# Encoder attention: the value product of a key tile moves in front of the next tile's third exponent bank

## The chip, the cores and the metric

One core of a Trainium2 chip runs the whole program. The metric is device microseconds of that core, from the first to the last instruction with what the launch adds around them; lower is better. Three runs of the kernel before are known, and a fourth execution was recorded by the hardware profiler.

## The reference

Eight batches hold 1444 context tokens and 100 query tokens, both of width 128. An encoder layer (16 heads of 8 columns) runs on the context, a decoder layer with self and cross attention on the queries, and a last sparse attention over the top ten rows follows. The change touches the encoder's attention, and the loop that computes its queries, keys and values:

```python
q = (xq @ wq.T + bq); k = (xkv @ wk.T + bk); v = (xkv @ wv.T + bv)   # heads of 8 columns
scores = jnp.einsum('bhqd,bhkd->bhqk', q, k) / jnp.sqrt(hd)
scores = scores + bias[None]                                          # relative position, 1444 x 1444 per head
attn = jax.nn.softmax(scores, axis=-1)
out = jnp.einsum('bhqk,bhkd->bhqd', attn, v)
```

## The kernel before, in words

**Phase 1** (`norm_and_project_phase`) normalises the context and projects it. On TensorE the batches 0 to 6 are a hardware loop (line 234, `hinted_loop`): `norm(b + 1)`, `project(b)`, `spread_deviation(b + 1)`; the register holds b, and each wait compares a semaphore with a value that a register instruction works out. VectorE's side of the same loop is already written out.

**Attention** (`attention_phase`) takes 16 heads times 8 batches = 128 units. The 1444 keys of a unit are 12 tiles of 121 (the last has 113), numbered t = 0 to 11. Each of the four 32-row strips of a tile is a matmul of its own in its own columns of the array, so four matmuls run side by side, and the trace shows them as "x4" or "x8". Per tile and unit TensorE issues six blocks, which this text calls by short names:

- **E0, E1, E2** (`exponents`, lines 734 to 749): logits of the tile's keys against the three thirds of the queries (482, 482, 480 columns), one PSUM bank each of `b_ps` (L745). Where the third lies within 126 positions of the tile, up to four matmuls with `ident3` add the band of the bias (L748). A bank may be written when ScalarE has read the same bank of the tile before (semaphore `exp_out`).
- **A0, A1** (`first_pass`, L730): the scores of a later unit, six tiles ahead, in halves of 722 queries, for the row maximum that VectorE takes (L679). There is one set of two banks per half: A1 of a tile waits until VectorE has read A1 of the tile before.
- **M** (`multiply`, L759): value product of a tile, fp32, `o_ps` += values x probs. It waits until ScalarE has written all three thirds of that tile's `probs`. M of tile 0 also waits for `padded` and for `copied`: the result of the unit before must have left `o_ps`.

The order is fixed in `unit` by the loops over t and c: E0 A0 E1 A1 E2 M, with M of the tile before (t - 1). In tile 0 the last block is `finish`: M of the unit before's tile 11, then a wait of TensorE's own sequencer until that product is complete (`multiplied`), and a mark for the loads (`unit_done`).

**ScalarE** (line 819) works through E0, E1, E2 of each tile in order, exp from PSUM to `probs`. After the three of tile 0 of unit u it copies the result of unit u - 1 out of `o_ps` (`copy_result`, L825), which sets `copied`; then come the tiles 1 to 11. `probs` has two slots, tile t uses slot t % 2, and ScalarE enters a slot when M has read it (`multiplied`).

Four units form the body of TensorE's attention loop (`hinted_loop`, line 797), 31 times round; the first and last units are written out. So 127 units begin with the `finish` of the one before.

Of the kernel before, what the change touches and what calls it, by code (L numbers as in the profile page):

```python
# [4 lines left out]
B, T, Q, D, H, HD = 8, 1444, 100, 128, 16, 8  # L5
# [47 lines left out]
def hinted_loop(nc, eng, start, end):  # L53

    return nc.Fori(start, end, engines=[eng.engine], hint_back_edge=True)
# [10 lines left out]
def done(n):  # L66

    return n + 1 + NC


def slot_free(n):

    return n + 1


def bank_free(n):

    return n + NC
# [6 lines left out]
def norm_and_project_phase(nc, m):  # L85
# [5 lines left out]
    with ctx:  # L91
# [98 lines left out]
        @block.tensor  # L190
        def _(pe):
            for s in (mean, var, q_mm, k_mm, v_mm, spread):
                pe.sem_inc(s, NC)

            def norm(b):
                for c in range(NC):
                    n, w = b * NC + c, CW[c]
                    pe.wait_ge(x_in[c], 16 * b + 16)
                    pe.wait_ge(centred, bank_free(n))
                    nc.tensor.matmul(mean_ps[:, 0:w], m.mean_w[:, :], x[:, c, 0:w], start=True, stop=True).then_inc(mean, 1)  # L200
                for c in range(NC):
                    n, w = b * NC + c, CW[c]
                    pe.wait_ge(squared, done(n))
                    if c == 0:
                        pe.wait_ge(dev, b + 1)
                    nc.tensor.matmul(var_ps[SUB * c:SUB * c + SUB, 0:CH], m.mean_w[:, 0:SUB], sq[:, c, 0:CH], start=True, stop=True).then_inc(var, 1)

            def spread_deviation(b):
                pe.wait_ge(recip, b + 2)
                for c in range(NC):  # L210
                    n, w = b * NC + c, CW[c]
                    pe.wait_ge(scaled, slot_free(n))
                    nc.tensor.matmul(r_ps[:, c, 0:w], pick[SUB * c:SUB * c + SUB, :], sd[SUB * c:SUB * c + SUB, 0:w], start=True, stop=True).then_inc(spread, 1)

            def project(b):
                for c in range(NC):
                    n, w = b * NC + c, CW[c]
                    pe.wait_ge(normed, done(n))
                    pe.wait_ge(q_out, bank_free(n))
                    nc.tensor.matmul(q_ps[:, 0:w], m.weight("e_q"), xn[:, c, 0:w], start=True, stop=True).then_inc(q_mm, 1)  # L220
                    pe.wait_ge(k_out, bank_free(n))
                    nc.tensor.matmul(k_ps[:, 0:w], m.weight("e_k"), xn[:, c, 0:w], start=True, stop=True).then_inc(k_mm, 1)
                    pe.wait_ge(v_out, bank_free(n))
                    for t in range(4):
                        rows = min(KT, w - KT * t)
                        last = nc.tensor.matmul(v_ps[0:rows, D * t:D * t + D], xn[:, c, KT * t:KT * t + rows], m.weight("e_v"), start=True, stop=True)
                    last.then_inc(v_mm, 1)

            pe.wait_ge(s_first, 16 * (3 + len(ROWV)))
            pe.wait_ge(picked, 2 + NC)  # L230
            norm(0)
            spread_deviation(0)
            pe.wait_ge(s_weights, 16)
            with hinted_loop(nc, pe, 0, B - 1) as b:
                norm(b + 1)
                project(b)
                spread_deviation(b + 1)
            project(B - 1)
# [207 lines left out]
SLOTS = 4  # L446
# [8 lines left out]
NE = len(QS)  # L455
# [13 lines left out]
def rows_of(t):  # L469
    return KT if t < NT - 1 else LAST  # L470


def strips_of(rows):

    return [(SUB * i, min(SUB, rows - SUB * i)) for i in range(4)]


def attention_phase(nc, m):
# [4 lines left out]
    with ctx:  # L483
# [234 lines left out]
        @block.tensor  # L718
        def _(pe):
            pe.sem_inc(multiplied, 2)  # L720
            pe.sem_inc(unit_done, SLOTS)
            pe.wait_ge(constants_in, 16 * (2 * SLOTS + 1))

            def first_pass(v, j, t, half):

                rows = rows_of(t)
                pe.wait_ge(maxed, v * NA + NH * t + half + 1)
                for c in range(2):
                    for p, w in strips_of(rows):
                        last = nc.tensor.matmul(a_ps[p:p + w, 2 * half + c, 0:KC], queries[j][0:A_ROWS, KT * t + p:KT * t + p + w],  # L730
                                                keys[j][0:A_ROWS, HALF * half + KC * c:HALF * half + KC * c + KC], start=True, stop=True)
                last.then_inc(scored, 1)

            def exponents(u, j, t, c):

                rows = rows_of(t)
                near = []
                for i, (p, w) in enumerate(strips_of(rows)):
                    lo = KT * t + p - HALO
                    a, z = max(lo, QS[c]), min(lo + BW, QS[c] + QL[c])  # L740
                    if a < z:
                        near.append((i, p, w, a, z, a - lo))
                pe.wait_ge(exp_out, u * (NE * NT) + NE * t + c + 1)
                for i, (p, w) in enumerate(strips_of(rows)):
                    last = nc.tensor.matmul(b_ps[p:p + w, c, 0:QL[c]], keys[j][0:ROWS, KT * t + p:KT * t + p + w], queries[j][0:ROWS, QS[c]:QS[c] + QL[c]],  # L745
                                            start=True, stop=all(x[0] != i for x in near), skip_group_check=True)
                for i, p, w, a, z, w0 in near:
                    last = nc.tensor.matmul(b_ps[p:p + w, c, a - QS[c]:z - QS[c]], ident3[:, 0:w], band[j][:, i, w0:w0 + z - a], start=False, stop=True, skip_group_check=True)  # L748
                last.then_inc(exps_in, 1)

            def multiply(u, j, t):

                rows = rows_of(t)
                pe.wait_ge(exp_out, u * (NE * NT) + NE * t + 2 * NE)
                if t == 0:
                    pe.wait_ge(padded, u + 1)
                    pe.wait_ge(copied, u + 1)
                for q in range(NQ):
                    last = nc.tensor.matmul(o_ps[32 * q:32 * q + 32, 0:QC], values[j][0:rows, t, :], probs[0:rows, t % 2, QC * q:QC * q + QC],  # L759
                                            start=(t == 0), stop=(t == NT - 1))  # L760
                last.then_inc(multiplied, 1)

            def unit(v, jv, with_b=True, with_last=True, with_next=True, with_a=True):

                u, j = v - 1, (jv - 1) % SLOTS
                if with_b:
                    pe.wait_ge(shift_in[j], (u - j) * (16 // SLOTS) + 16)
                for t in range(NT):
                    later = t + A_AHEAD >= NT
                    va, ja, ta = v + later, (jv + later) % SLOTS, (t + A_AHEAD) % NT  # L770
                    ahead = with_next if later else with_a
                    if ahead and ta == 0:
                        pe.wait_ge(loaded[ja], (va - ja) * (LOADS * 16 // SLOTS) + LOADS * 16)
                    for c in range(NE):
                        if with_b:
                            exponents(u, j, t, c)
                        if ahead and c < NH:
                            first_pass(va, ja, ta, c)
                    if with_b:
                        if t > 0:  # L780
                            multiply(u, j, t - 1)
                        elif with_last:
                            finish(u - 1, (j - 1) % SLOTS)

            def finish(u, j):

                multiply(u, j, NT - 1)
                pe.wait_ge(multiplied, u * NT + NT + 2)
                pe.sem_inc(unit_done, 1)  # L789

            pe.wait_ge(loaded[0], LOADS * 16)
            for t in range(A_AHEAD):
                for half in range(NH):
                    first_pass(0, 0, t, half)
            unit(0, 0, with_b=False)
            unit(1, 1, with_last=False)
            with hinted_loop(nc, pe, 0, (NU - 4) // SLOTS) as it:
                for k in range(SLOTS):
                    unit(it * SLOTS + 2 + k, (2 + k) % SLOTS)
            unit(NU - 2, (NU - 2) % SLOTS)  # L800
            unit(NU - 1, (NU - 1) % SLOTS, with_next=False)
            unit(NU, NU % SLOTS, with_next=False, with_a=False)
            finish(NU - 1, (NU - 1) % SLOTS)
# [1384 lines left out]
```

## Time and profile before

| what | value |
|---|---|
| median of 3 runs | 4908.56 us (4901.74 to 4912.13) |
| profiled execution, its own time | 4894.44 us |
| its span, first to last instruction | 4892.8 us |
| busy in the span | PE 89%, DVE 72%, ACT 62%, PEld 48%, POOL 28% |
| mean granted TensorE clock | 0.934 |
| copies of a unit's result (L825), first to last | 353.8 to 3636.0 us, 128 of them |

The profiled execution stands 14.12 us under the median of the runs. PE is TensorE's matmuls, PEld its weight loads, DVE is VectorE, ACT is ScalarE, POOL is GpSimd. The busy shares are means over stages; attention holds the longest, and there the timeline shows block after block. The chain that ended last, which the page prints, covers the decoder's end only, so it says nothing on attention. In a timeline row the first number is the start, the second how long the merged group lasted; an idle time stands in brackets with the engine that ended it. The end of a matmul is modelled, so the lengths of blocks are read from the start of one to the start of the next.

### The profile page before, as it was taken

The page shows a single profiled execution, that of the slowest core. Times are in us where ns is not written, and L with a number is a line of the kernel's source. Part 1 is how long each engine was busy: PE and PEld are TensorE (multiplying, and loading weights), DVE is VectorE, ACT ScalarE, POOL GpSimd, SP SyncE. Part 2 cuts the span into 40 slices and gives each one's busy share as a digit, 9 for nine tenths or more (in the row PEclk, how much of TensorE's full clock was granted, in tenths as well). Part 3 has the DMA queues.
Part 4 walks back from the last instruction along what each step waited for, and adds up shares of the span by engine and source line. Part 5 has one row for each costly group of instructions (what it writes and reads, how often), then busy time and mean ns, then how long its engine had stood idle before and what let it go on. Part 6 is the DMA issues. An engine that isn't in the chain of part 4 may idle for free. (4 is left out here: it accounts for less than half of the span.)

```text
span 4892.8 us, 187135 instructions
## 1 busy us (share of the span) xinstructions
PE 4356.9 (89%) x70882; PEld 2370.5 (48%) x70882; DVE 3544.1 (72%) x7484; ACT 3036.7 (62%) x5455; POOL 1352.8 (28%) x2290
## 2 busy tenths in 40 slices
PE   5669999999999999999999999999978886799968
PEld 1225555555555555555555555555533434534436
DVE  6668888888888888888888888888852224577522
ACT  2337777777777777777777777777764342134422
POOL 5643232332323323233232322323212222300000
PEclk7769999999999999999999999999989997689978
DMA  4631111111111111111111111111113232201012
GB/s 138 160 80 46 41 40 49 37 44 46 41 45 39 46 44 37 49 38 42 43 44 40 40 49 35 45 44 40 35 41 109 86 110 65 56 14 39 21 40 65
DMA packets 204001, 259.91 MB, mean 53 GB/s; under 512 B 121003, under 2 KB 162011, under 8 KB 203090
## 3 DMA queue, kind: packets, MB, share of 16 engines
q0 software_dynamic: 91136, 145.97, 11.7%
q1 hardware_dynamic: 112082, 102.51, 7.8%
q8 instruction: 612, 10.03, 0.8%
q14 instruction: 171, 1.40, 0.1%
HBM read 183.82 MB, written 61.86 MB: 50 GB/s over the span
## 5 line engine op out<-in xcount | busy, mean ns | idle before, releaser
L679 DVE CUSTOM_DVE_ANT_0 a_ps<-a_ps,strip 121x722 f32<-121x722 f32 (+1 forms) x3072 | 2747.1, 931 | 484.9 <-PE a_ps L730 369.2
L819 ACT ACTIVATE probs<-b_ps 121x482 f32<-121x482 f32 (+3 forms) x4608 | 2477.6, 571 | 806.7 <-PE b_ps L748 480.9
L745 PE MATMUL b_ps<-queries,keys 111*32 111x482 bf16 (+3 forms) x18432 | 1830.9, 371 | 136.9 <-issue 96.1
L730 PE MATMUL a_ps<-keys,queries 108*32 108x361 bf16 (+1 forms) x24576 | 1568.7, 324 | 56.2 <-DMA v_in<-d_v 30.5
L759 PE MATMUL o_ps<-probs,values 121*32 121x361 f32 x12288 | 1241.6, 470 | 0.4 <-ACT probs L819 0.4
L730 PEld LDWEIGHTS a_ps<-keys,queries 108*32 108x32 bf16 (+1 forms) x24576 | 593.4, 97 | 642.9 <-DVE tops L679 361.8
L745 PEld LDWEIGHTS b_ps<-queries,keys 111*32 111x32 bf16 (+1 forms) x18432 | 560.4, 97 | 618.8 <-ACT probs L819 273.4
L748 PE MATMUL b_ps<-band,ident 96*32 96x284 bf16 (+40 forms) x8704 | 659.3, 248 | 0.0
L562 POOL DMA_DIRECT2D queries<-d_qp x384 | 223.7, 582 | 1336.7 <-PEq L789 1304.6
L759 PEld LDWEIGHTS o_ps<-probs,values 121*32 121x32 f32 x12288 | 384.8, 112 | 172.4 <-issue 1.8
L679 DVE DVE_READ_ACCUMULATOR2_ANT tops<- 121x1 f32 (+1 forms) x3072 | 432.0, 141 | 0.0
L748 PEld LDWEIGHTS b_ps<-band,ident 96*32 96x32 bf16 (+1 forms) x8704 | 294.1, 97 | 176.4 <-issue 112.3
L1644 ACT ACTIVATE x_probs<-x_s_ps 121x800 f32<-121x800 f32 x192 | 160.8, 838 | 236.6 <-PE x_s_ps L1587 236.6
L1542 PE MATMUL x_m_ps<-x_keys,x_qs 32*100 32x481 f32 (+1 forms) x768 | 261.7, 674 | 2.9 <-POOL x_qs L1518 2.0
L578 POOL CAST pieces<-shift 121x12 bf16<-121x12 f32 x128 | 24.8, 194 | 824.4 <-DVE shift L686 824.4
L563 POOL DMA_DIRECT2D keys<-d_kp x384 | 219.9, 573 | 39.0 <-issue 25.1
L1668 DVE TENSOR_REDUCE x_tops<-x_m_ps 100x1 f32<-100x481 f32 x256 | 156.4, 653 | 61.5 <-PE x_m_ps L1542 61.3
L553 POOL TENSOR_SCALAR strip<-strip,edges 121x1331 f32<-121x1331 f32 (+1 forms) x64 | 189.5, 2961 | 17.3 <-POOL strip L553 9.6
L1584 PE MATMUL x_s_ps<-x_qs,x_keys 32*121 32x400 f32 (+1 forms) x768 | 181.1, 548 | 0.0
L1062 DVE SCALAR_TENSOR_TENSOR c_x<-c_f_ps,vec,c_x 128x484 f32<-128x484 f32 (+1 forms) x24 | 17.3, 719 | 161.5 <-PE c_f_ps L980 161.5
L1025 ACT ACTIVATE hid<-c_f_ps,vec 128x484 f32<-128x484 f32 (+1 forms) x96 | 63.5, 661 | 80.2 <-PE c_f_ps L976 74.7
L976 PE MATMUL c_f_ps<-c_xn,w 128*128 128x484 f32 (+1 forms) x192 | 97.7, 647 | 14.4 <-DVE c_xc L1057 14.4
(263 smaller groups left out, 3234.2 us busy)
## 6 DMA issues: line engine op xcount, KB each, us to landing
band<-d_band POOLq DMA_DIRECT2D x128, 213.0 KB, 3.0
queries<-d_qp POOLq DMA_DIRECT2D x384, 67.7 KB, 2.7
keys<-d_kp POOLq DMA_DIRECT2D x384, 67.7 KB, 2.8
strip<-in_line POOLq DMA_DIRECT2D x48, 328.0 KB, 3.8
keys<-d_step POOLq DMA_DIRECT2D x128, 101.5 KB, 3.2
d_att<-result SPq DMA_DIRECT2D x512, 11.3 KB
d_vc<-c_vc SPq DMA_DIRECT2D x24, 257.1 KB
x_vals<-d_vc SPq DMA_DIRECT2D x8, 771.4 KB
```

The source lines that it names most:

```text
L553: nc.gpsimd.tensor_scalar(part, part, edges[p:w, side:side + 1], None, ALU.subtract).then_inc(strip_ready[i], 1)
L562: pool.dma_start(queries[j][24 * s:24 * s + 24, 0:T], src).then_inc(loaded[j], 16)
L563: pool.dma_start(keys[j][24 * s:24 * s + 24, :], m.d_kp[b, :, bass.ds(first, HD), :]).then_inc(loaded[j], 16)
L679: nc.vector.tensor_tensor_reduce(out=block_ps, in0=block_ps, in1=strip[i][0:rows, x0:x0 + HALF].rearrange("p (c x) -> p c x", c=2), scale= ...
L730: last = nc.tensor.matmul(a_ps[p:p + w, 2 * half + c, 0:KC], queries[j][0:A_ROWS, KT * t + p:KT * t + p + w], keys[j][0:A_ROWS, HALF * hal ...
L745: last = nc.tensor.matmul(b_ps[p:p + w, c, 0:QL[c]], keys[j][0:ROWS, KT * t + p:KT * t + p + w], queries[j][0:ROWS, QS[c]:QS[c] + QL[c]], ...
L748: last = nc.tensor.matmul(b_ps[p:p + w, c, a - QS[c]:z - QS[c]], ident3[:, 0:w], band[j][:, i, w0:w0 + z - a], start=False, stop=True, ski ...
L759: last = nc.tensor.matmul(o_ps[32 * q:32 * q + 32, 0:QC], values[j][0:rows, t, :], probs[0:rows, t % 2, QC * q:QC * q + QC], start=(t == 0 ...
L819: nc.scalar.activation(probs[0:rows, t % 2, QS[c]:QS[c] + QL[c]], b_ps[0:rows, c, 0:QL[c]], ACT.Exp).then_inc(exp_out, 1)
L1542: nc.tensor.matmul(m_ps[0:Q, bank, 0:w], qs[v % XSLOTS][32 * g:32 * g + 32, k, :], keys[v % XSLOTS][32 * g:32 * g + 32, lo:lo + w], start= ...
L1584: nc.tensor.matmul(s_ps[0:rows, g, 0:GHEADS * Q], keys[j][32 * g:32 * g + 32, KT * t:KT * t + rows], qs[j][32 * g:32 * g + 32, :, :].rearr ...
L1644: nc.scalar.activation(probs[n % 2][0:rows, 2 * i:2 * i + 2, :], s_ps[0:rows, 2 * i:2 * i + 2, 0:GHEADS * Q], ACT.Exp).then_inc(exp_out, 1)
```

## The change

The value product M of tile t - 1 (in tile 0: `finish`) is issued when the loop over c stands at the third bank, before E2 instead of after it. A tile's blocks are now E0 A0 E1 A1 M E2. And phase 1's loop on TensorE is written out in Python instead of running as a hardware loop. No instruction of arithmetic is added or removed.

```diff
--- before.py
+++ after.py
@@ -231,7 +231,7 @@
             norm(0)
             spread_deviation(0)
             pe.wait_ge(s_weights, 16)
-            with hinted_loop(nc, pe, 0, B - 1) as b:
+            for b in range(B - 1):
                 norm(b + 1)
                 project(b)
                 spread_deviation(b + 1)
@@ -772,15 +772,15 @@
                     if ahead and ta == 0:
                         pe.wait_ge(loaded[ja], (va - ja) * (LOADS * 16 // SLOTS) + LOADS * 16)
                     for c in range(NE):
+                        if with_b and c == NE - 1:
+                            if t > 0:
+                                multiply(u, j, t - 1)
+                            elif with_last:
+                                finish(u - 1, (j - 1) % SLOTS)
                         if with_b:
                             exponents(u, j, t, c)
                         if ahead and c < NH:
                             first_pass(va, ja, ta, c)
-                    if with_b:
-                        if t > 0:
-                            multiply(u, j, t - 1)
-                        elif with_last:
-                            finish(u - 1, (j - 1) % SLOTS)
 
             def finish(u, j):
```

On TensorE, at tile 0 of a unit (a unit of the attention loop's body; `probs0` is the slot of the unit before's tile 11; L754 is the wait of M, L788 the wait of `finish` for its end), before:

```order
L743 REGISTER_ALU
L745 MATMUL b_ps<-queries1,keys1 32x480 x3
L745 MATMUL b_ps<-queries1,keys1 25x480
L754 ISA
L759 MATMUL o_ps<-probs,values0 32x361 x4
L788 ISA
L743 REGISTER_ALU
L745 MATMUL b_ps<-queries1,keys1 32x482 x3
L745 MATMUL b_ps<-queries1,keys1 25x482
L748 MATMUL b_ps<-band1,ident3 32x279
```

Here E2 of tile 0 (480 columns) leads, then come the product, the wait for its end, and E0 of tile 1 (482 columns, with bands). The same place of TensorE's program in the changed kernel:

```order
L754 ISA
L759 MATMUL o_ps<-probs,values0 32x361 x4
L788 ISA
L743 REGISTER_ALU
L745 MATMUL b_ps<-queries1,keys1 32x480 x3
L745 MATMUL b_ps<-queries1,keys1 25x480
L743 REGISTER_ALU
L745 MATMUL b_ps<-queries1,keys1 32x482 x3
L745 MATMUL b_ps<-queries1,keys1 25x482
L748 MATMUL b_ps<-band1,ident3 32x279
```

The product and the wait behind it (L788) now stand between A1 and E2 of tile 0; E0 of tile 1 follows E2 directly.

On TensorE, the end of tile 1 of the same unit and the start of tile 2; the value product is that of tile 0 (`probs1`), which waits for `copied`; before:

```order
L743 REGISTER_ALU
L745 MATMUL b_ps<-queries1,keys1 32x480 x3
L745 MATMUL b_ps<-queries1,keys1 25x480
L759 MATMUL o_ps<-probs,values1 32x361 x4
L743 REGISTER_ALU
L745 MATMUL b_ps<-queries1,keys1 32x482 x3
L745 MATMUL b_ps<-queries1,keys1 25x482
L748 MATMUL b_ps<-band1,ident3 32x284 x3
```

Here E2 of tile 1 stands ahead of the product, and E0 of tile 2 behind it. The same place of TensorE's program in the changed kernel:

```order
L754 REGISTER_ALU
L759 MATMUL o_ps<-probs,values1 32x361 x4
L745 MATMUL b_ps<-queries1,keys1 32x480 x3
L745 MATMUL b_ps<-queries1,keys1 25x480
L743 REGISTER_ALU
L745 MATMUL b_ps<-queries1,keys1 32x482 x3
L745 MATMUL b_ps<-queries1,keys1 25x482
L748 MATMUL b_ps<-band1,ident3 32x284 x3
```

The register instruction that works out the awaited count moved from line 743 to line 754 with the block that now comes first; E2 uses the same count.

On TensorE in phase 1, the head of the loop over batches, as a piece of the difference:

```order
-L234 UNCONDITIONAL_BRANCH
-L234 BRANCH_PREFETCH_HINT
-L234 ISA
-L199 ISA
-L200 MATMUL mean_ps<-x,mean_w 128x484
-L199 REGISTER_ALU
-L200 MATMUL mean_ps<-x,mean_w 128x484
-L199 REGISTER_ALU
+L200 MATMUL mean_ps<-x,mean_w 128x484 x2
 L200 MATMUL mean_ps<-x,mean_w 128x476
```

The branch, its hint and the register instructions are gone; the same matmuls stand there seven times. On VectorE, ScalarE, GpSimd and SyncE the order of instructions is the same as before.

## Rows read from the trace of the kernel before

**Rows 1.** page, section 1, first line: busy us (share of the span) xinstructions

```profile
PE 4356.9 (89%) x70882; PEld 2370.5 (48%) x70882; DVE 3544.1 (72%) x7484; ACT 3036.7 (62%) x5455; POOL 1352.8 (28%) x2290
```

**Rows 2.** two stretches of attention: us, busy per engine (x instructions), PEclk, DMA share, GB/s

```profile
500.00:1500.00 1000.00, 953.77 (x19314) 535.98 (x19310) 861.02 (x1930) 765.82 (x1430) 308.44 (x591) 0.99 0.18 43
...
2500.00:3500.00 1000.00, 951.06 (x19120) 530.63 (x19116) 852.44 (x1911) 759.36 (x1416) 302.22 (x581) 0.98 0.17 41
```

**Rows 3.** timeline, from one M to the next (start us, us, engine, line, instruction)

```profile
1994.77 0.81 PE L759 MATMUL o_ps<-probs,values 121*32 121x361 f32 x8
...
1995.38 0.41 PE L745 MATMUL b_ps<-queries,keys 111*32 111x482 bf16 x4
...
1995.91 1.67 ACT L819 ACTIVATE probs<-b_ps 121x482 f32<-121x482 f32 x3 [0.32 <-PE b_ps L745]
...
1996.75 0.94 PE L759 MATMUL o_ps<-probs,values 121*32 121x361 f32 x8
```

**Rows 4.** timeline, a unit's tiles 0 and 1 at full clock

```profile
1251.94 1.52 ACT L819 ACTIVATE probs<-b_ps 121x482 f32<-121x482 f32 x3 [0.40 <-PE b_ps L748]
...
1252.47 0.38 PE L745 MATMUL b_ps<-queries,keys 111*32 111x480 bf16 x4
...
1252.67 0.79 PE L759 MATMUL o_ps<-probs,values 113*32 113x361 f32 x8
...
1253.53 0.47 ACT L825 ACTIVATE result<-o_ps 128x361 f32<-128x361 f32 x1
...
1253.78 0.39 PE L745 MATMUL b_ps<-queries,keys 111*32 111x482 bf16 x4 [0.32 <-PE o_ps L759]
...
1254.41 1.53 ACT L819 ACTIVATE probs<-b_ps 121x482 f32<-121x482 f32 x3 [0.41 <-PE b_ps L748]
...
1255.14 0.79 PE L759 MATMUL o_ps<-probs,values 121*32 121x361 f32 x8
```

**Rows 5.** page, section 5, ScalarE exponents: xcount | busy us, mean ns | idle before, releaser

```profile
L819 ACT ACTIVATE probs<-b_ps 121x482 f32<-121x482 f32 (+3 forms) x4608 | 2477.6, 571 | 806.7 <-PE b_ps L748 480.9
```

**Rows 6.** line L825, ScalarE copy: duration ns min/median/max, first and last start us

```profile
L825 ACT ACTIVATE result<-o_ps x128: 472/473/494, 353.8 to 3636.0; 128x361 f32<-128x361 f32 x128
```

**Rows 7.** timeline, tile 2 of the same unit, where A1 waits for VectorE

```profile
1256.39 0.39 PE L745 MATMUL b_ps<-queries,keys 111*32 111x482 bf16 x4
...
1256.50 0.14 DVE L679 DVE_READ_ACCUMULATOR2_ANT tops<- 121x1 f32 x1
...
1256.70 0.12 PEld L730 LDWEIGHTS a_ps<-keys,queries 108*32 108x32 bf16 x8 [0.19 <-DVE tops L679]
...
1256.70 0.49 PE L730 MATMUL a_ps<-keys,queries 108*32 108x361 bf16 x8
```

**Rows 8.** timeline, tiles 0 and 1 of a unit behind a back edge

```profile
1176.27 0.68 PE L745 MATMUL b_ps<-queries,keys 111*32 111x480 bf16 x4
...
1176.63 1.51 PE L759 MATMUL o_ps<-probs,values 113*32 113x361 f32 x8
...
1176.98 0.57 ACT L819 ACTIVATE probs<-b_ps 121x480 f32<-121x480 f32 x1 [0.18 <-PE b_ps L745]
...
1178.43 0.59 PE L745 MATMUL b_ps<-queries,keys 111*32 111x482 bf16 x4 [0.28 <-PE o_ps L759]
...
1180.41 0.78 PE L759 MATMUL o_ps<-probs,values 121*32 121x361 f32 x8
```

**Rows 9.** granted clock (PEclk, third number from the end) of a stretch in it

```profile
1176.00:1178.00 2.00, 2.00 (x24) 0.79 (x16) 1.84 (x4) 1.38 (x3) 0.00 (x0) 0.57 0.00 0
```

**Rows 10.** timeline, the attention loop's back edge

```profile
2002.88 0.81 PE L759 MATMUL o_ps<-probs,values 121*32 121x361 f32 x8
...
2007.01 0.59 PE L745 MATMUL b_ps<-queries,keys 111*32 111x482 bf16 x4 [3.33 <-issue]
```

**Rows 11.** timeline, the back edge of the projection loop

```profile
203.24 1.08 PE L213 MATMUL r_ps<-sd,pick 32*128 32x484 f32 x6
...
204.25 1.08 PE L200 MATMUL mean_ps<-x,mean_w 128*128 128x484 f32 x2
```

## The prediction

> **What bounds the kernel now.** The page's first line comes first: TensorE is busy for 89% of the span, VectorE 72%, ScalarE 62% [rows 1]. That is a mean over stages, so the second view cuts two stretches of 1000 us out of attention: TensorE is busy for 951 to 954 us in each, VectorE for 852 to 861, ScalarE for 759 to 766, at a granted clock of 0.98 to 0.99 [rows 2]. TensorE bounds attention, and the blocks' order matters only where it makes TensorE wait. The third view, the timeline, shows a tile: M starts at 1994.77, the next tile's E0 at 1995.38 (so M takes 0.61), the next M at 1996.75; a tile takes 1.98. ScalarE waits 0.32 in it, for E0, which stands behind M [rows 3]. At a unit's start TensorE does stand still: M of the old unit's tile 11 starts at 1252.67, E0 of tile 1 only at 1253.78, 1.11 later, of which M is 0.61; the row shows 0.32 of modelled idle time behind the product, which is the wait of `finish` for its end [rows 4].
>
> **The steady tiles: nothing.** The change moves M by one block. Between A1 of a tile and A0 of the next the same three blocks stand as before (E2, M, E0), so what VectorE gets, and when, does not change, as long as M does not wait. M and E2 wait for the same thing, ScalarE's third exponent of the tile before. What is late next is that exponent: its input, E2, now comes 0.61 later. The new chain from one M to the next is M 0.61, then E2 to the start of its exponent, then the exponent 0.57 [rows 5], then the signal back to TensorE. From a bank's start to its exponent passes 0.53 without bands (1995.38 to 1995.91) [rows 3] and 0.63 with four (1253.78 to 1254.41) [rows 4]. A signal takes 0.06: VectorE ends at 1256.64, the waiting weight load starts at 1256.70 [rows 7]. The sum is 1.77 in tiles 0 to 6 and 1.87 in tiles 7 to 11, where the band lies in E2; the tile takes 1.98. The product arrives 0.11 after its data at worst: I take zero. ScalarE's 0.32 of idle time moves from before the first exponent to before the third, and covers the shift; the cost if that margin fails is the second rival.
>
> **The unit's start: a new wait.** In tile 0 the product stands with the wait for its own end behind it, and E2 of tile 0 now stands behind both. Behind E2, on ScalarE, are queued its exponent and then the copy of the old result, and M of tile 0 (one tile later) waits for that copy. Count from the start of the old unit's last product. Before, the third exponent ended at 1253.46 (1251.94 and 1.52), the copy ran from 1253.53 to 1254.00, 1.33 after the product's start, and M of tile 0 started at 1255.14, at 2.47: the copy was 1.14 early [rows 4]. Now:
>
> - E2 of tile 0 starts at 1.11, where E0 of tile 1 started; its exponent at 1.11 + 0.53 = 1.64.
> - The copy. Three exponents together take 1.52 to 1.53 [rows 4] where one takes 0.57 [rows 5], so one follows another after 0.47 while it is still being written. If the copy follows like that, it starts at 2.11 and with 0.47 [rows 6] ends at 2.58. If it waits for the exponent's end as it seems to in rows 4 (1253.46 to 1253.53, 0.07), it starts at 1.64 + 0.57 + 0.07 = 2.28 and ends at 2.75.
> - M of tile 0 can start 0.06 later, at 2.64 or 2.81. Its place in the order is still 2.47, since the blocks before it are the same ones. It is late by 0.17 or 0.34. In every row TensorE's blocks run in the order of the program, so nothing passes it.
>
> I take 0.17. In rows 4 the copy also waited for the product, so its 0.07 is no measure of what an exponent in front costs. The Trainium skill ("ScalarE: Activation LUTs", section "What ACT_TABLE_LOAD costs") says that back-to-back ACTIVATEs overlap by about 93 ns, whatever the function; by it the copy would follow as the exponents do and the sum keeps 0.17, without it 0.34. No row shows a copy directly behind an exponent that it did not wait for otherwise.
>
> A part is given back. In tile 2, A1 waits for VectorE anyway: E1 starts at 1256.39 and A1's weights at 1256.70 [rows 7], 0.31 for a block that takes 0.20 undisturbed (1252.47 to 1252.67) [rows 4]. What VectorE owes there was begun before the delay, so up to 0.10 may go into that wait. But A0 of tile 2 stands behind the delay, and A1 of tile 3 waits for what VectorE makes after that. I take 0.05 back, of 0 to 0.10. Net 0.12 per unit, between 0.07 and 0.34.
>
> **How often.** 127 units start behind another. 31 of them have the loop's back edge before them, and some of these run at the lower clock: the stretch from 1176 to 1178 was granted 0.57 on the mean, so most of it was spent at the half level, 1.2 GHz [rows 9]. There the product takes so long that the chain fits: 1.80 to the next block, 0.71 from E2 to its exponent, 0.47 and 0.47 and 0.06 make 3.51, where M of tile 0 comes at 3.78 [rows 8]. Those pay nothing. A granted clock of 0.98 to 0.99 [rows 2] is 1 to 2% short, so the half level holds 2 to 4% of the 3282 us between the first and the last copy [rows 6], 66 to 131 us; the stretch in rows 8 lasts about 4 us, so 16 or more. I take 21 of the 31, which leaves 106 (96 to 111). The term is 106 x 0.12 = 12.7 us, between 96 x 0.07 = 6.7 and 111 x 0.34 = 37.7.
>
> **The back edge.** After the loop's last block TensorE stands idle for 3.33 us [rows 10], 31 times. The last block is now E2 instead of M. Before, M started 0.20 behind an E2 without bands (1252.47 to 1252.67) [rows 4]; now E2 starts 0.61 behind M, 0.41 later. If the gap counts from the last block, that is 31 x 0.41 = 12.7 us; if it counts from the branch, nothing, since both blocks wait for the same exponent and the sequencer that may issue one may issue the other. I take 2 us, nearer to nothing for that reason.
>
> **Phase 1** written out: zero. At the loop's end one product group runs from 203.24 for 1.08 us and the next starts at 204.25, before it ends [rows 11]; no time is lost at that edge, and the register instructions lie beside waits for VectorE.
>
> **The sum** is 12.7 + 2, some 15 us on the profiled execution: 4894.44 becomes 4909.4. That execution lies 14.1 us under the median of the runs; on the median 4908.56 + 15 = 4924 us. The bounds give 6.7 and 37.7 + 12.7 = 50.4 us, 4915 to 4959 us.
>
> **The rivals.**
>
> - **Nothing to measure.** The copy's lateness goes wholly into VectorE's wait of tile 2 (0.10) or the chain is some 0.1 shorter than its rows: then 106 x 0.05 + 2 or less, under 8 us, about 4913 us. For it: the lateness of 0.17 is a difference of long sums. Against it: every link has a row, and the copy would have to be ready 0.17 sooner. Chance 0.28.
> - **Every tile pays.** The margin in tiles 7 to 11 is 0.11 us. Before, the product's weights could be loaded while E2 ran, 0.20 [rows 4]; if the product needs more than 0.11 of lead between its signal and its start, each of 5 x 127 = 635 tiles is late by 0.05 to 0.10, 32 to 64 us more: 4955 to 4987 us. Against it: in rows 7 the weights start 0.06 after VectorE's signal and the matmuls with them, so that no lead is needed. Chance 0.14.
> - **Faster, by the projection loop.** If its back edge costs what the attention loop's does, the seven copies save up to 7 x 3.33 = 23 us [rows 10], 4886 us, if the unit's start costs nothing; it decides the sign if an edge costs over 2.1 us (15 / 7). Against it: rows 11 show no gap at that edge. The Trainium skill ("Runtime: NRT & Kernel Launch", section "Instruction fetch mechanics") says that a taken branch whose target is not in the engine's instruction buffer stalls for a fetch, and that kernels therefore prefer full unrolling. The trace agrees for the long loop (3.33 us) and shows no stall for the short one. Chance 0.10.
>
> **How the numbers follow.** My forecast has 0.48. A measurement of this kernel tells about 0.2% from no change, 9.8 us. Slower by more than that: the forecast and the second rival, 0.62. Within it: 0.28. Faster: 0.10. The range reaches down into the no-change case and up into the second rival, 4903 to 4975 us, and leaves out the third rival and the upper end of the second.
>
> **What would show it.** Right: in the profile after, a unit's copy (L825) ends later than M of tile 0 could start, and M of tile 0 stands 2.6 to 2.7 us after the product before it instead of 2.47, with TensorE idle in front and ScalarE's copy as releaser; steady tiles stay at 1.98 with ScalarE's idle time before the third exponent, and phase 1 ends when it did. Wrong: M of tile 0 still at 2.47 (first rival), idle time before M in tiles 8 to 11 (second), or attention starting some 20 us sooner (third).

## The result and the profile after

The changed kernel takes 4801.42 us (median of 4 runs, 4797.62 to 4802.86) beside 4909.08 us of the kernel before on the same chip: a ratio of 0.9782, 95% interval 0.9765 to 0.9799. It is 108 us faster; the prediction was 4924 us, slower, with a range from 4903.

The page and the two stretches of attention, in the changed kernel (columns as in [rows 1] and [rows 2]):

```profile
span 4796.0 us, 187064 instructions
PE 4324.8 (90%) x70882; PEld 2367.5 (49%) x70882; DVE 3543.3 (74%) x7484; ACT 2856.7 (60%) x5455; POOL 1351.4 (28%) x2290
```

```profile
500.00:1500.00 1000.00, 975.72 (x19895) 551.37 (x19895) 886.52 (x1988) 732.59 (x1473) 316.43 (x610) 1.00 0.18 44
2500.00:3500.00 1000.00, 974.29 (x19823) 550.18 (x19819) 883.62 (x1983) 730.12 (x1467) 291.20 (x581) 1.00 0.17 41
```

In 1000 us TensorE now does 19,895 matmuls instead of 19,314, and the granted clock of the stretch is 1.00 instead of 0.99 (0.98 in the second) [rows 2]. ScalarE's copy, one per unit, dates the attention phase:

```profile
L825 ACT ACTIVATE result<-o_ps x128: 467/467/473, 353.9 to 3546.1; 128x361 f32<-128x361 f32 x128
```

The first copy starts at 353.9, as before (353.8), the last at 3546.1 instead of 3636.0 [rows 6]. So phase 1 ends when it did, and 90 of the 97 us between the two spans come out of attention. A full-clock unit start and the tile behind it, TensorE and ScalarE alone, answering to [rows 4] and [rows 3]:

```profile
1307.33 0.78 PE L759 MATMUL o_ps<-probs,values 113*32 113x361 f32 x8
...
1308.43 0.59 PE L745 MATMUL b_ps<-queries,keys 111*32 111x480 bf16 x8 [0.32 <-PE o_ps L759]
...
1308.87 0.57 ACT L819 ACTIVATE probs<-b_ps 121x480 f32<-121x480 f32 x1 [0.86 <-PE b_ps L745]
...
1309.34 0.47 ACT L825 ACTIVATE result<-o_ps 128x361 f32<-128x361 f32 x1
...
1309.91 0.19 PEld L759 LDWEIGHTS o_ps<-probs,values 121*32 121x32 f32 x8 [0.31 <-issue]
1309.95 0.81 PE L759 MATMUL o_ps<-probs,values 121*32 121x361 f32 x8
...
1311.91 0.84 PE L759 MATMUL o_ps<-probs,values 121*32 121x361 f32 x8
```

M of tile 0 stands 2.62 behind the old unit's last product (1307.33 to 1309.95) instead of 2.47: the predicted wait is there. The next M comes 1.96 later, a steady tile as before. So the time was not won here. It was won at the back edge of TensorE's attention loop [rows 10]:

```profile
1958.97 0.78 PE L759 MATMUL o_ps<-probs,values 121*32 121x361 f32 x8
1959.58 0.37 PE L745 MATMUL b_ps<-queries,keys 111*32 111x480 bf16 x4
...
1960.52 0.39 PE L745 MATMUL b_ps<-queries,keys 111*32 111x482 bf16 x4 [0.47 <-issue]
```

The idle time is 0.47 us where it was 3.33. The stretch right behind it (granted clock third from the end, as in [rows 9]) no longer runs at 1.2 GHz; the second row here is the kernel before, behind the edge of [rows 10]:

```profile
1960.00:1962.00 2.00, 1.53 (x40) 1.11 (x36) 1.07 (x3) 1.44 (x3) 0.00 (x0) 1.00 0.04 8
```

```profile
2007.00:2009.00 2.00, 1.99 (x28) 1.39 (x32) 0.40 (x1) 0.72 (x2) 0.00 (x0) 0.50 0.03 8
```

Over attention as a whole the clock records of the kernel before hold 21 stretches at 1.2 GHz (92 us together), all of them at back edges; those of the changed kernel hold one (3.4 us). The ledger of the 89.0 us (TensorE's attention went from 3353.1 to 3264.1 us): the gap at the 30 turns adds up to 91.5 us before and 21.3 after, 70 us less (the 31st turn ends without a jump back and without a gap); the sum of the median tile periods of a unit (from the E0 of one tile to the next) rose from 24.617 to 24.690 us, 9 us for 127 units; some 28 us remain. The lower-clock stretches that are gone are worth more than that: before, the unit behind an edge took 26.79 us on the mean at the 21 edges with such a stretch and 24.91 at the other nine, 39 us in all. So some 11 us were lost again elsewhere: the units that touch no edge took 25.08 us on the mean instead of 24.86, which is more than the medians show, and was not followed up.

What TensorE waits for there is told by its instruction fetches, a queue of their own in the page's section 3, 16 KB a packet (q8). First before, then after:

```profile
q8 instruction: 612, 10.03, 0.8%
```

```profile
q8 instruction: 585, 9.58, 0.9%
```

And the bytes moved around one back edge, in 40 slices of 0.15 us; of the kernel before from 2002 to 2008, of the changed one from 1957 to 1963:

```profile
GB/s 0 0 0 0 0 0 0 0 0 0 0 0 0 0 0 109 0 0 0 0 0 0 0 0 0 0 0 0 0 0 0 0 0 0 0 109 0 0 0 0
```

```profile
GB/s 0 0 58 0 109 0 0 0 0 0 0 0 0 0 0 0 0 0 0 0 0 0 0 0 0 109 0 0 0 0 0 0 0 0 0 0 0 0 0 0
```

Each 109 is one instruction packet (the 58 is another queue's). Before, the packet begins at 2004.3, when the turn's last product had already ended (2003.69), and the next unit begins at 2007.01. After, it begins at 1957.7, ahead of the last block, and the unit begins at 1960.52.

The jump itself has a row: the branch instruction on TensorE's sequencer (PEldq; duration in ns, minimum, median and maximum). The attention loop's before and after, then the projection loop's in the kernel before:

```profile
L797 PEldq COMPARE_BRANCH  x31: 88/3545/3918, 450.0 to 3569.1; - x31
```

```profile
L797 PEldq COMPARE_BRANCH  x31: 88/1423/1680, 449.3 to 3471.8; - x31
```

```profile
L234 PEldq COMPARE_BRANCH  x7: 88/228/261, 48.4 to 229.0; - x7
```

In each loop the shortest is the last, which does not jump. In the attention loop the branch ends 1.35 to 1.52 us behind the end of the fetch, at all 30 measured turns of both kernels, and E0 follows within 0.37 to 0.44. At the median the fetch begins 1.02 us behind the branch's own start before, and 1.21 us ahead of it after. So the idle time is the branch waiting for its target's instructions. In the projection loop, which fetches nothing while it turns, a jump takes 0.23 to 0.26 us.

### The profile page after: what moved, and what is told of

The parts are those of the page before. It is cut to its first block and busy times, and to the rows that moved or that the text cites. A ratio compares the mean times of both kernels' runs of the same rounds, so it can differ in the third digit from the quotient of the medians.

```text
span 4796.0 us, 187064 instructions
## 1 busy us (share of the span) xinstructions
PE 4324.8 (90%) x70882; PEld 2367.5 (49%) x70882; DVE 3543.3 (74%) x7484; ACT 2856.7 (60%) x5455; POOL 1351.4 (28%) x2290
## 5 line engine op out<-in xcount | busy, mean ns | idle before, releaser
L819 ACT ACTIVATE probs<-b_ps 121x482 f32<-121x482 f32 (+3 forms) x4608 | 2325.7, 573 | 920.2 <-PE b_ps L748 492.1
L745 PE MATMUL b_ps<-queries,keys 111*32 111x482 bf16 (+3 forms) x18432 | 1601.7, 367 | 68.2 <-PE o_ps L759 40.3
L759 PE MATMUL o_ps<-probs,values 121*32 121x361 f32 x12288 | 1221.7, 467 | 5.7 <-ACT probs L819 4.4
L748 PE MATMUL b_ps<-band,ident 96*32 96x284 bf16 (+41 forms) x8704 | 662.5, 246 | 0.0
```

Of the source, the lines that this page charges most:

```text
L819: nc.scalar.activation(probs[0:rows, t % 2, QS[c]:QS[c] + QL[c]], b_ps[0:rows, c, 0:QL[c]], ACT.Exp).then_inc(exp_out, 1)
```

## The experiments

**The theories.** *Layout*: writing out the projection loop lengthens TensorE's program ahead of the attention loop by 667 instructions (1814 to 2481 in the trace's records, each turn counted once), so the loop, 4263 instructions long, begins and ends at other places of the 256-instruction blocks in which code is fetched; 667 is 2 x 256 + 155. The Trainium skill ("Runtime: NRT & Kernel Launch", section "Instruction fetch mechanics") gives that block, 16 KiB, and says that a taken branch out of the buffered window stalls for a fetch. The trace agrees: its packets are of 16 KB, and the branch rows above wait for one. *Order*: E2 instead of M as the turn's last block shortens the edge. *Phase 1*: the written-out projection loop saves its own time. In the expectations a gap is what a unit's start behind the edge takes longer than at other units; in the table it is the idle time from the modelled end of the turn's last block to E0.

**1: the first part alone**

```
-            with hinted_loop(nc, pe, 0, B - 1) as b:
+            for b in range(B - 1):
```

> The kernel before with one part of the change alone: the projection loop of TensorE written out, the value product left behind the third exponent bank. Layout theory (the 98 us came from the instruction addresses of the attention loop, which the written-out loop shifts by 667 instructions): fast, about 4792 us, that is the changed kernel less some 9 us for the wait at the start of a unit that is not here; gaps at the back edge of TensorE's attention loop about 0.9 us instead of 3.2, and one or no stretch at the lower clock behind them instead of 21. Order theory (the value product in front shortens the back edge itself): about 4909 us, gaps 3.2 us. Phase-1 theory (the written-out loop saves its time in the projection phase): fast, but attention would begin over 50 us earlier than in the kernel before and its units would still take 26.0 us.

**2: the second part alone**

```
                     for c in range(NE):
+                        if with_b and c == NE - 1:
+                            if t > 0:
+                                multiply(u, j, t - 1)
...
-                    if with_b:
-                        if t > 0:
-                            multiply(u, j, t - 1)
...
```

> The kernel before with the other part of the change alone: the value product moved in front of the third exponent bank, the projection loop kept as a loop. Layout theory: about 4918 us (the 4909 of before and 0.07 to 0.09 us in each of 127 units, about 9 us, for the value product of tile 0 that now waits at the start of a unit); gaps at the back edge stay at about 3.2 us, some 20 stretches at the lower clock. Order theory: about 4801 us, gaps of 0.9 us. Phase-1 theory: about 4918 us.

**3: neither part, the code shifted by 155**

```
+            for _ in range(80):
+                pe.sem_inc(pad, 1)
...
+            for _ in range(75):
+                pe.sem_inc(pad, 1)
             pe.wait_ge(loaded[0], LOADS * 16)
```

> The kernel before, whole, with 155 increments of a semaphore that nobody reads put into TensorE's program ahead of the attention loop (80 at the end of the projection phase, 75 at the start of the attention phase, where TensorE waits for loads anyway), nothing computed differently. They put the attention loop at the same place modulo 256 instructions as in the changed kernel. Layout theory: as the first run, 4790 to 4800 us, gaps of about 0.9 us. Order theory and phase-1 theory: 4909 us or a little more, gaps of 3.2 us.

**4: both parts, the code shifted back** (the same edit of the changed kernel, with 50 and 51)

> The changed kernel with 101 such increments (50 and 51 at the same two places), which put its attention loop where the kernel before has it, modulo 256 instructions. Layout theory: slow again, 4900 to 4920 us, gaps of about 3.2 us and some 20 stretches at the lower clock. Order theory and phase-1 theory: 4801 us or a little more, gaps of 0.9 us.

Measured, with 5 and 6 below: ratio to the kernel before on the same chip; then, over 30 turns, the medians of when the last fetch ahead of E0 began (counted from the end of the turn's last block), of the gap, and of E0 behind that fetch's end; the fetches of a turn; and the lower-clock stretches in attention.

```
kernel                     median us   ratio [95%]              fetch    gap   E0     fetches  low
before (profiled first)                                         +0.14   3.03   1.77     18      21
changed                    4801.42   0.9782 [0.9765, 0.9799]    -2.35   0.74   1.85     17       1
1 loop written out only    4784.65   0.9776 [0.9757, 0.9795]    -2.27   0.65   1.80     17       0
2 move only                4924.83   1.0063 [1.0042, 1.0084]    +0.13   2.97   1.77     18      25
3 before, shift 155        4784.75   0.9778 [0.9758, 0.9797]    -2.03   1.00   1.78     17       0
4 changed, shift 101       4915.48   1.0025 [1.0002, 1.0048]    +0.09   3.08   1.77     18      26
5 before, shift 50         4882.96   0.9968 [0.9952, 0.9984]    -0.12   2.78   1.78     18      18
6 before, shift 100        4961.05   1.0143 [1.0109, 1.0178]    -0.34   2.57   1.79     18      31
```

Four runs settle it for the layout theory. The third run contains no part of the change, only 155 increments that nobody reads, and has the whole gain; the fourth contains the whole change and has lost it. It is not the increments as such: 101, 50 and 100 of them (runs 4 to 6) bring no such gain. The move alone makes the kernel slower and leaves the gap alone. Turn by turn, E0 begins 1.72 to 1.96 us behind the end of that fetch in every kernel of this table, and the branch ends 1.35 to 1.54 us behind it, so the gap is set by when the fetch begins. With 18 fetches a turn it begins 0.65 to 1.02 us (medians) after the branch has started, with 17 it begins 0.90 to 1.21 us before. The edge in the kernel with the loop written out only, with M last in the turn, against the 3.33 of [rows 10]:

```profile
1949.76 0.81 PE L759 MATMUL o_ps<-probs,values 121*32 121x361 f32 x8
1951.01 0.39 PE L745 MATMUL b_ps<-queries,keys 111*32 111x482 bf16 x4 [0.45 <-ACT probs L819]
```

The profile names ScalarE as the one that ended the wait, but there too it is the branch: its row ends at 1950.63, 1.36 us behind the fetch (1949.27), and E0 comes 0.38 later, as at the other edges; the exponent that this E0 needs, the first of tile 11, had ended at 1949.45. The second run's 31 us (20 to 41) are more than the move's tile periods: those sum to 24.704 us a unit, 11 us in all. The gaps are not longer (90.0 us against 91.5); the clock records hold 25 low stretches instead of 21, 113 us instead of 92. What the other 20 us are made of was not separated further.

**5 and 6: between the two placements** (only the second of the two pads of run 3, with 50 and 100)

> The kernel before with 50 unread increments ahead of TensorE's attention loop (all at the start of the attention phase). The first four runs settled that the address decides; this asks how. Gradual theory (the block of instructions at the jump's target is asked for at a fixed place near the loop's end, so each instruction that lies between that place and the jump hides part of the fetch): at 4263 instructions in four units of 25.2 us, 23.6 ns each, 50 instructions take 1.2 us off the gap: 2.0 us instead of 3.2, some 35 us less time for the gaps, and the stretches at the lower clock fewer but not gone: 4840 to 4880 us. Step theory (the loop covers either 17 or 18 blocks, and only the extra block costs): gap 3.2 us and 4909 us, or 0.9 us and 4790 us, nothing between.

> The same with 100 increments. Gradual theory: 2.4 us off the gap of 3.2, so 0.8 us, at or near the floor that 155 increments gave (0.8 to 1.2 us); no stretches at the lower clock behind the gaps; 4785 to 4800 us. Step theory: either of the two levels, 4909 or 4790 us.

Neither theory had this. The fetch moves ahead by only some 0.2 us for 50 instructions, not 1.2, and a turn keeps its 18 fetches; so far it is the step theory. But shift 100 is the slowest kernel of all, though its gap is shorter than before. Its trace shows a second stall behind the edge:

```profile
2034.96 0.84 PE L759 MATMUL o_ps<-probs,values 121*32 121x361 f32 x8
2038.31 0.49 PE L745 MATMUL b_ps<-queries,keys 111*32 111x482 bf16 x4 [2.51 <-issue]
...
2039.70 0.88 PE L730 MATMUL a_ps<-keys,queries 108*32 108x361 bf16 x7
2041.08 0.46 PE L730 MATMUL a_ps<-keys,queries 108*25 108x361 bf16 x1 [0.50 <-issue]
```

The eight matmuls of one A1 are cut into seven and one: the eighth starts at 2041.08, 1.01 us behind the seventh, where neighbours are 0.03 apart. The cut lies 61 recorded instructions behind the loop's first one, in all 30 measured turns; an instruction packet began at 2038.7, 2.4 us before it. I read it as the end of the target's block. By that the loop of the kernel before begins some 161 instructions ahead of its block's end, shift 100 leaves 61, and shift 155 puts the head within 6 recorded instructions of the boundary; from there a turn needs 17 blocks instead of 18. And the clock fell at all 30 measured edges of this kernel; around the one shown,

```profile
2038.00:2046.00 8.00, 6.91 (x79) 3.28 (x81) 2.88 (x7) 3.43 (x7) 0.60 (x1) 0.57 0.05 9
2046.00:2140.00 94.00, 92.60 (x1908) 51.20 (x1904) 84.77 (x191) 74.76 (x140) 32.02 (x61) 1.00 0.20 50
```

it is 0.57 on the mean of 8 us and 1.00 in the rest of the turn; the records hold 6.8 us at 1.2 GHz in nearly every turn, 212 us in all.

**7: both loops of TensorE written out**

```
-            with hinted_loop(nc, pe, 0, (NU - 4) // SLOTS) as it:
+            for it in range((NU - 4) // SLOTS):
```

> The kernel before with both loops of TensorE written out, the projection loop and the attention loop of 31 turns (the value product stays behind the third exponent bank). No jump is left in attention. If the 0.8 to 0.9 us that the back edge still takes in the fast placement are the jump's, 31 of them go: about 26 us, 4755 to 4765 us. If straight code of 132,000 instructions is fetched no faster than it is needed, the gaps come back as stalls elsewhere and the time is 4785 us or more.

4731.17 us (4724.8 to 4734.2), ratio 0.9659 [0.9629, 0.9688]: better than the better end of the forecast. Its page:

```profile
span 4732.5 us, 179406 instructions
...
q8 instruction: 544, 8.91, 0.8%
```

The straight code takes fewer fetches than the loop, 544, since the loop fetched its 17 or 18 blocks anew every turn, and no gap appears where the turns met. Of the 53 us to run 1 (taken on another chip) some 20 are the gaps (19.7 us over 30 turns there). Another 17 lie in tile 0 of a unit, which takes 2.314 us instead of 2.447 at the median, 127 times; 7,658 instructions fewer are recorded, 7,347 of them the sequencer's ALU_OP, which points to the register arithmetic for awaited counts, but that was not isolated. What the rest is made of was not separated.

**8: the copy in front of the third exponent**

```
-                exponentiate(u, range(1))
+                exponentiate(u, range(1), range(NE - 1))
                 copy_result(u - 1, 1 - i)
+                exponentiate(u, range(1), range(NE - 1, NE))
```

> The changed kernel with ScalarE's copy of a unit's result set in front of tile 0's third exponent instead of behind it. Theory of the unit start (the value product of tile 0 waits for this copy, which ScalarE starts only behind the third exponent): in tile 1 the distance from the second first-pass block to the value product falls from 459 to 312 ns, and tile periods lose up to the 0.07 us per unit that the move cost, 9 us in 127 units: about 4792 us. Rival: the third exponent of tile 0 then runs behind the 0.47 us copy and hands the delay to tile 1: no gain or a loss of up to 0.3 us per unit, 4801 to 4840 us.

4779.84 us (4775.29 to 4785.85), ratio 0.9764 [0.9733, 0.9795]. The unit's start, timeline:

```profile
1302.36 0.79 PE L759 MATMUL o_ps<-probs,values 113*32 113x361 f32 x8
1303.30 0.47 ACT L825 ACTIVATE result<-o_ps 128x361 f32<-128x361 f32 x1 [0.26 <-PE o_ps L759]
...
1304.83 0.79 PE L759 MATMUL o_ps<-probs,values 121*32 121x361 f32 x8
```

The copy starts 0.94 behind the product instead of 2.01, and M of tile 0 is back at 2.47; from A1 to M in tile 1 it is 312 ns, as expected. The tile periods of a unit fall to 24.596 us, 0.094 under the changed kernel's: the wait at the unit's start is ScalarE's copy. The intervals of the ratios are too wide to show those 12 us by themselves.

**9 and 10: the price of the move in the fast placement** (the changed kernel, and run 1's kernel, again)

> The changed kernel itself once more, on the same chip as the next run, for the price of the move alone in the fast placement. Theory of the unit start: tile periods of a unit add up to 24.69 us here and 24.61 in the kernel with the loop written out alone, 0.08 us in each of 127 units: this run 10 us (0.2%) slower than the next. Rival: the wait at the start of a unit is taken back elsewhere: the two alike within 3 us.

> The kernel before with TensorE's projection loop written out and the value product left behind the third exponent bank, once more beside the changed kernel: 10 us less than it by the theory of the unit start, about 4788 us; alike within 3 us by its rival.

4794.33 against 4782.45 us, 12 us; ratios 0.9806 [0.9787, 0.9824] and 0.9781 [0.9766, 0.9796], which overlap by a little. So the times alone do not show it; with the tile periods (24.693 and 24.612, 0.081 x 127 = 10 us) the move is a small loss, as the theory of the unit's start has it.

**11: 40 further**

> The same with 40 unread increments at the start of the attention phase. So far the fetch of the block at the jump's target began between 0.6 us behind the last product's end (shift 0) and 2.3 us ahead of it (shift 667), and the next unit began 1.75 us after that fetch had ended. If the fetch begins still earlier with 40 more, by 0.5 us or more, the gap falls from 0.83 to 0.3 us or less: 31 times 0.5 us, about 15 us off: 4773 us. If 0.4 to 0.8 us are the least a jump takes, the time stays at 4788 us. If the loop's end passes into the next block, the gap is 3 us again and the time 4900 us.

4777.51 us, ratio 0.9779 [0.9761, 0.9797], no different from run 10. The fetch began 2.43 us ahead of the last block's end instead of 2.28 and the gap was 0.50 instead of 0.61. The place of the loop, once it needs 17 blocks, is worth little more.

**12: all together**

> The changed kernel with the attention loop written out too and ScalarE's copy set in front of tile 0's third exponent: all that helped so far, and the move. Written out without the move the kernel took 4731 us. If the move costs nothing once the copy is early (tile periods of a unit 24.60 against 24.61 us with loops), the same within 5 us, 4726 to 4736 us; if the move brings what it was thought to bring, the steady tiles get shorter than 1.97 to 2.09 us and the time falls below 4720 us.

4733.39 us, ratio 0.9688 [0.9671, 0.9705], tile periods 24.471 against 24.478 us of run 7: the same. With its wait gone the move costs nothing and brings nothing. Runs 7 and 12 beat both kernels.

## Why the prediction was wrong

- **Steady tiles: nothing.** Right. M to M is 1.96 in the rows above; the periods of single tiles changed (tile 2 from 2.080 to 1.970, tile 3 from 1.984 to 2.104 at the median), but those of tiles 2 to 11 together hardly did (20.19 and 20.13). The second rival, every tile pays, did not happen.
- **The unit's start.** Right, and nearly to size: 2.62 where the working had 2.64. Two errors in it cancelled. E2 to its exponent was 0.44 (1308.43 to 1308.87), not 0.53, and from the copy's end to the product it was 0.14, not 0.06. The choice between the copy's two places is decided by a row: it starts 0.47 behind the start of an exponent that takes 0.57, so they overlap by 0.10. The Trainium skill's rule that back-to-back ACTIVATEs overlap by about 93 ns ("ScalarE: Activation LUTs", section "What ACT_TABLE_LOAD costs") agrees. One sign did not show: the profile puts the idle time in front of the product to "issue" (0.31 in the row above) and not to ScalarE's copy. That the copy causes it is shown by run 8, where the wait goes when the copy comes earlier. Of the 0.15 of lateness some 0.07 was given back, where 0.05 was taken. The term is 9 to 11 us by the tile periods, where 12.7 stood.
- **The back edge: "I take 2 us" of 0 to 12.7.** For the move that was right at its lower end: run 2 has 90.0 us of gaps over 30 turns where the kernel before has 91.5. For the change as a whole it was the failed step, together with the next. The 3.33 us of [rows 10] were taken as the price of a jump, whatever stood around it. They were mostly the branch's wait for a fetch that began only after the branch had, and 2.3 of them went. The working also counted 31 jumps; there are 30, since the last turn does not jump back.
- **"Phase 1 written out: zero".** Its own time was zero, as rows 11 had it and the first copy confirms. The step failed in counting only that time: the longer code moved the attention loop, which was worth 70 us in gaps and some 28 at the clock, net of what was lost elsewhere.
- **The third rival** had the sign and named the rule on taken branches, but in the wrong loop: it asked whether the projection loop's own edge cost 3.33 us, and seven edges at that price give 23 us, not these 98. The projection loop's branch has a row in the kernel before: six jumps of 0.23 to 0.26 us. The rows that spoke were already there: 30 idle stretches that nothing but "issue" released, and the slow stretches [rows 8, 9] right behind them. Their clock was used to scale the wait at the unit's start; it was not asked what would end the stretches themselves.

## What to carry to other kernels

An edit that adds or removes instructions on an engine moves every loop behind it on that engine; before an edit is credited with a gain or a loss, compare the idle time at the back edges, and shift the code by unread increments as a control. Where a loop's back edge shows idle time released by "issue" on the engine that bounds the kernel, price it by what that idle time does to the clock too, and try the loop written out: here that was worth more than any placement of it. And in a chain of estimates, ask of each long idle row what sets it, even if the edit does not touch it.

## What had not been expected of the hardware

- 155 idle instructions ahead of a loop of 4263 took 2.2% off the kernel, and 100 added 1.4%.
- At all 30 measured turns of each kernel with a loop in the table, the first matmul behind the jump came 1.72 to 1.96 us after the end of the last instruction fetch before it; such a fetch took 0.9 to 1.5 us. The branch's own row ended 1.35 to 1.54 us after it.
- Why the fetch begins when it does is open. The turns that need 18 blocks asked for the last one around or behind the last block's end and after the branch had begun, those that need 17 some 2 us ahead of that end and before the branch began, with a small drift inside each kind. The loop also carries a prefetch hint (BRANCH_PREFETCH_HINT, recorded once a turn, behind the jump); no run leaves it out, so what it does is not shown.
- A taken jump of TensorE took 0.22 to 0.26 us in two shorter loops of this program that fetched nothing while they turned (the projection loop, and one of 309 recorded instructions a turn at L938), 3.5 us in the attention loop before and 1.4 us after (medians).
- Gaps of 2.6 to 3.1 us (medians) went with a stretch at 1.2 GHz at many edges (17 to 30 of the 30 measured), gaps of 1.0 us or less with none. No run had a median between.
